# Expert dispatch by fetching: rows stored in token order, blocks gathered by index, slot data from one-hot products

## Chip, cores, metric

One core of one Trainium2 chip runs the whole program. The metric is the device time of one execution in microseconds (us), lower is better. TensorE is called PE, its weight loads PEld, VectorE DVE, ScalarE ACT, GpSimd POOL and SyncE SP.

## What is computed

Two layers over an input of 8 sequences x 512 tokens x 128 features (4,096 tokens). The first three parts (a state-space scan, two layers of local attention with a gated network, a second state-space layer) aren't touched by the change. The last part is a mixture of experts with one expert for each token:

```
x = x + layernorm(y)                      residual of the part before
xn = layernorm(x)
expert = argmax(xn @ centroids.T)         8 experts
alpha = sigmoid(affinity of that expert)
h  = layernorm(xn) * ln_g[expert] + ln_b[expert]
f  = relu(h @ w1[expert] + b1[expert]) @ w2[expert] + b2[expert]     128 -> 512 -> 128
out = x + layernorm(xn + alpha * f)
```

The layer norm of `xn` is only a scaling of the row by a second inverse deviation (`rstd2`), as its mean is zero. The output is in token order.

## The kernel before

The 4,096 tokens are 32 tiles of 128 (NT = 32). The last part, `stage3`, has two blocks with a barrier of all engines and a clearing of semaphores between them.

`stage3_dispatch` (L1727) puts the tokens in order of expert. DVE and ACT make `x`, `xn` and `rstd2` in four groups of eight tiles, into the tile `rows`, which has 259 values for each token: x, xn, alpha, the token's number (id) and rstd2 (L1691). PE transposes `xn` and multiplies by the centroids (L1883 to L1901). A chain of small DVE instructions (L1803 to L1825) then finds the expert, counts the tokens of each expert with two products of PE (L1904, L1905), and works out each token's slot: a slot is a row of a DRAM table of 39 blocks x 128 rows (BLOCKS = 32 + 7), in which each expert starts at a whole block. POOL writes the table with 32 indirect DMAs, one for each tile (L1855 to L1857), and waits until they have landed. Since some slots stay free, the table was filled before with a pad row whose id lies outside the output: `stage3_load` issues that prefill (5,050.5 KB, L1721) on SP during the part before.

`stage3_experts` (L1909) runs over the 39 blocks. SP loads block i from the table with a plain DMA (L1943) into a ring of 18 buffers. For block i, in the order in which each engine's program has them:

- ACT, turn i: `scale_row(i+2)` (L2005, waits for the load of block i+2), `copy_weights(i+2)` (L1999), half of `relu(i)` (L2014).
- PE, turn i: `transpose(i+2)` (L1951), `up(i+1)` (L1960), `down(i)` (L1973, L1975).
- DVE, turn i: `affine(i+2)` (L2037), half of `relu(i+1)` (L2045), `residual(i)` with its moments (L2053 to L2057), and `normed(i-3)` (L2065).
- POOL, for each group of three blocks: three conversions of ids (L2092), one power for three inverse deviations (L2094), then for each block: wait for `normed(i)`, add x (L2097), and store the 128 rows of the block to their tokens with an indirect DMA (L2100), which drops rows whose id is outside.

All engines run their programs strictly in order; only semaphores tie them together. The loop of POOL in the kernel before:

```
for i in range(g * TRIPLE, (g + 1) * TRIPLE):
    pool.wait_ge(S.norm, i + 1)
    step(pool, pool.tensor_tensor(res..., blk[... C_X ...], ALU.add), S.sum, i + 1)
    pool.wait_ge(S.idx, i + 1)
    pool.indirect_dma_start(out=out, ..., in_=res[:, ring(i), :], ...)
```

Of the kernel before, what the change touches and what calls it, by code (L numbers as in the profile page):

```python
# [20 lines left out]
P = 128  # L21
# [1675 lines left out]
def stage3_load(nc, ctx, dram):  # L1697

    sb = lambda n, s, t=F32: ctx.enter_context(nc.sbuf_tensor(f"s3_{n}", s, t))
    S = semaphores(nc, ctx, "w3", "small pad prefill ids " + " ".join(f"w{e}" for e in range(EXPERTS)) + " b2")  # L1700
    WS = EXPERTS + P + NT + BLOCKS + EXPERTS * NT + EXPERTS + NT
    small = sb("small", [P, WS])
    wts = sb("wts", [P, EXPERTS, EW + FF])
    b2 = sb("b2", [1, EXPERTS, D])
    pad = sb("pad", [P, ROW])
    rows = sb("rows", [P, NT, ROW])
    scratch = nc.dram_tensor("by_expert", [BLOCKS * P, ROW], F32).ap()
    loaded = [S[4 + e] for e in range(EXPERTS)]
    cols, o = {}, 0
    for name, n in (("cent", EXPERTS), ("before", P), ("thresholds", NT), ("blocks", BLOCKS), ("reset", EXPERTS * NT),  # L1710
                    ("ones", EXPERTS), ("ids", NT)):
        cols[name] = small[:, o:o + n]
        o += n
    def issue(sp, e):
        if e == 0:
            sp.dma_start(small[:, :], dram["e_small"]).then_inc(S.small, 16)
            sp.dma_start(pad[:, :], dram["e_pad"]).then_inc(S.pad, 16)
            sp.dma_start(b2[:, :, :], dram["eb2"]).then_inc(S.b2, 16)
        if e == 1:
# [7 lines left out]
def stage3_dispatch(nc, con, y, x, w, experts_of):  # L1727
# [5 lines left out]
    with ExitStack() as ctx:  # L1733
        sb = lambda n, s, t=F32: ctx.enter_context(nc.sbuf_tensor(f"d3_{n}", s, t))
        S = semaphores(nc, ctx, "d3", "ystat ymom yvar yrstd yoff ynorm xsum xstat xmom xvar xrstd xoff xnorm var2 rstd2 "
                       "nt xT aff ex own onehot count slots sent")
# [8 lines left out]
        owner, slot_f, slots = sb("owner", [P, BLOCKS]), sb("slot_f", [P, NT]), sb("slots", [P, NT], I32)  # L1745
        ps_n = ctx.enter_context(nc.psum_tensor("d3_ps_n", [P, 2, 512], F32))
        ps_a = ctx.enter_context(nc.psum_tensor("d3_ps_a", [P, 512], F32))
        ps_c = ctx.enter_context(nc.psum_tensor("d3_ps_c", [P, 512], F32))
        block = ctx.enter_context(nc.Block())
# [3 lines left out]
        affinity = ps_a[:, 0:NT * EXPERTS].rearrange("p (t e) -> p t e", e=EXPERTS)  # L1753

        @block.vector
        def _(dve):
# [43 lines left out]
            dve.tensor_copy(rows[:, :, C_ID], w["ids"]).then_inc(w["S"].ids, 1)  # L1800
# [11 lines left out]
            own(dve.reciprocal(rows[:, :, C_ALPHA], alpha[:, :]))  # L1812
# [12 lines left out]
            dve.tensor_copy(slots[:, :], slot_f[:, :]).then_inc(S.slots, 1)  # L1825
# [3 lines left out]
            own(dve.tensor_copy(experts_of, owner[0:1, :]))  # L1829

        @block.gpsimd
        def _(pool):
            def root(i, g):
                veps, done, off = ((S.yvar, S.yrstd, S.yoff), (S.xvar, S.xrstd, S.xoff))[i]
                pool.wait_ge(veps, g + 1)
                step(pool, pool.tensor_tensor(rstd[:, i, group(g)], diff[:, i, group(g)], con["mhalf"][:, 0:G], ALU.pow), done, g + 1)
                pool.tensor_tensor(offset[:, i, group(g)], mean[:, i, group(g)], rstd[:, i, group(g)], ALU.mult).then_inc(off, 1)

            def second_root(g):
                pool.wait_ge(S.var2, 3 * g + 3)  # L1840
                pool.tensor_tensor(rows[:, group(g), C_RSTD], diff[:, 1, group(g)], con["mhalf"][:, 0:G], ALU.pow).then_inc(S.rstd2, 1)
# [8 lines left out]
            pool.wait_ge(w["S"].prefill, 16)  # L1850
            pool.wait_ge(w["S"].ids, 1)
            pool.wait_ge(S.rstd2, GROUPS)
            pool.wait_ge(S.xnorm, NT)
            pool.wait_ge(S.slots, 1)
            for t in range(NT):  # L1855
                pool.indirect_dma_start(out=w["scratch"], out_offset=bass.IndirectOffsetOnAxis(ap=slots[:, t:t + 1], axis=0),
                                        in_=rows[:, t, :], in_offset=None).then_inc(S.sent, 16)  # L1857
            pool.wait_ge(S.sent, NT * 16)
# [48 lines left out]


def stage3_experts(nc, con, w, experts_of, out):  # L1909
# [3 lines left out]
    LOADS, RING = 18, 9  # L1913
    wts, loaded = w["wts"], w["loaded"]
    with ExitStack() as ctx:
        sb = lambda n, s, t=F32: ctx.enter_context(nc.sbuf_tensor(f"e3_{n}", s, t))
        S = semaphores(nc, ctx, "e3", "free wcopy xh xt xl up hidA hidV down res stat mom var rstd norm sum idx "
                       + " ".join(f"load{i}" for i in range(LOADS)) + " " + " ".join(f"store{i}" for i in range(RING)))
        loads = [S[17 + i] for i in range(LOADS)]
        stores = [S[17 + LOADS + i] for i in range(RING)]  # L1920
# [5 lines left out]
        ids = sb("ids", [P, RING], I32)  # L1926
# [9 lines left out]

        @block.sync
        def _(sp):
            for i in range(BLOCKS):
                if i >= LOADS:  # L1940
                    sp.wait_ge(S.sum, i - LOADS + 1)
                    sp.wait_ge(S.idx, i - LOADS + 1)
                sp.dma_start(blk[:, of(i), :], w["scratch"][i * P:(i + 1) * P, :]).then_inc(loads[of(i)], 16)  # L1943
# [48 lines left out]
        def _(act):  # L1992
# [8 lines left out]
            def scale_row(i):  # L2001
                act.wait_ge(loads[of(i)], (i // LOADS + 1) * 16)
                if i >= 2:
                    act.wait_ge(S.xt, i - 1)
                act.activation(xh[:, i % 2, :], blk[:, of(i), C_XN:C_XN + D], ACT.Identity,  # L2005
                               scale=blk[:, of(i), C_RSTD:C_RSTD + 1]).then_inc(S.xh, 1)
# [24 lines left out]
        def _(dve):  # L2031
# [53 lines left out]
        def _(pool):  # L2085
            for g in range(groups):
                k = ring(g * TRIPLE)
                for i in range(g * TRIPLE, (g + 1) * TRIPLE):
                    pool.wait_ge(loads[of(i)], (i // LOADS + 1) * 16)
                    if i >= RING:  # L2090
                        pool.wait_ge(stores[ring(i)], (i // RING) * 16)  # L2091
                    pool.tensor_copy(ids[:, ring(i):ring(i) + 1], blk[:, of(i), C_ID:C_ID + 1]).then_inc(S.idx, 1)  # L2092
# [14 lines left out]
def stage3(nc, con, y_tok, x_tok, w, out):  # L2107
    with ExitStack() as ctx:
        experts_of = ctx.enter_context(nc.sbuf_tensor("s3_experts_of", [1, BLOCKS], I32))
        stage3_dispatch(nc, con, y_tok, x_tok, w, experts_of[0:1, :])  # L2110
        stage3_experts(nc, con, w, experts_of, out)


def layout3(a, np):
# [6 lines left out]
    pad = np.zeros((P, ROW), f)  # L2121
    pad[:, C_ID] = NOWHERE
# [6 lines left out]
                                   np.arange(NT)[None, :].astype(f) * P + np.arange(P)[:, None].astype(f)], 1).astype(f),  # L2129
        "e_pad": pad,  # L2130
# [67 lines left out]
```

## Time and profile before

| what | us |
|---|---|
| three timed runs | 1744.88, 1743.89, 1733.26 (median 1743.89) |
| the profiled execution, its own time | 1732.27 |
| span of its profile | 1730.5 |

The span is what the profile covers; 1.8 us of the execution lie outside it. Times inside the trace are counted from the start of the span. Busy is the time in which an engine executed instructions; a timeline row gives start, duration, engine, line, operation, output<-inputs, and in brackets the idle time of the engine before it and what ended it. A landing time is from the start of an issue of a DMA until its data have landed.

### The profile page before, as it was taken

To read this page: it belongs to the slowest core of one execution; us is meant where nothing else is said; L and a number is where in the kernel's file an instruction comes from. 1 tells how busy PE (TensorE), PEld (TensorE's weight loads), DVE (VectorE), ACT (ScalarE), POOL (GpSimd) and SP (SyncE) were. 2 spreads that over 40 slices of the span, in tenths; PEclk is the share of its full clock that TensorE was granted. 3 is DMA by queue.
4 is the path that set the end of the run, shared out by engine and by line. 5 is a ranking of instruction groups with operands and counts; after the bars stand their busy time and mean duration, and the time that the engine had idled before them with its cause. 6 is when DMAs were issued, how large, how long until landed. Compare 5 with 4: busy or idle time off the path is not lost. (4 is left out here: it accounts for less than half of the span.)

```text
span 1730.5 us, 30612 instructions
## 1 busy us (share of the span) xinstructions
PE 1320.2 (76%) x9787; PEld 889.0 (51%) x9851; DVE 1208.1 (70%) x3201; ACT 990.3 (57%) x2258; POOL 710.7 (41%) x782
## 2 busy tenths in 40 slices
PE   2377788567888889898889888886389999450984
PEld 1134444335566555566656566564256666340873
DVE  5788888457888777777667888874467777730663
ACT  4755555346776776777676677774344535530551
POOL 1367777633333343333323333331222323445465
PEclk9667776778999999999999999997689989755997
DMA  2000000201111101111110111110014101003210
GB/s 56 0 0 1 1 1 1 101 16 23 29 23 23 26 20 25 29 23 29 23 26 21 26 29 23 23 26 21 0 53 123 32 16 31 2 22 116 66 53 14
DMA packets 44495, 50.78 MB, mean 29 GB/s; under 512 B 21025, under 2 KB 32163, under 8 KB 44210
## 3 DMA queue, kind: packets, MB, share of 16 engines
q1 hardware_dynamic: 41554, 42.48, 9.5%
q0 software_dynamic: 2784, 6.35, 1.1%
q8 instruction: 81, 1.33, 0.3%
q14 instruction: 76, 0.62, 0.1%
HBM read 17.15 MB, written 11.97 MB: 17 GB/s over the span
## 5 line engine op out<-in xcount | busy, mean ns | idle before, releaser
L925 ACT ACTIVATE a_prob<-a_psS,a_nmax,a_rc 128x128 f32<-128x128 f32 x512 | 192.3, 456 | 154.0 <-DVE a_nmax L1114 153.0
L759 PE MATMUL a_psA<-s_wqkv,a_hT 128*128 128x512 f32 x384 | 189.8, 632 | 21.9 <-DVE a_o L1123 11.9
L1023 POOL TENSOR_TENSOR a_qr<-a_cq,a_sq_rot 128x512 f32<-128x512 f32 x64 | 81.5, 1273 | 298.2 <-DVE a_sq_rot L1089 298.2
L1112 DVE TENSOR_REDUCE a_mraw<-a_psS 128x4 f32<-128x512 f32 x128 | 87.7, 685 | 102.6 <-PE a_psS L778 102.3
L759 PEld LDWEIGHTS a_psA<-s_wqkv,a_hT 128*128 128x128 f32 x384 | 70.7, 197 | 101.6 <-issue 76.4
L399 POOL TENSOR_TENSOR s_root<-s_ss,con_sb 128x4 f32<-128x4 f32 x104 | 104.7, 1007 | 31.7 <-DVE s_ss L356 28.1
L854 PE MATMUL a_psT<-a_fnT,s_up 128*128 128x512 f32 x192 | 97.8, 633 | 22.5 <-issue 13.4
L1026 POOL TENSOR_TENSOR a_ck<-a_ck,a_sk_rot 128x512 f32<-128x512 f32 x64 | 81.6, 1275 | 75.5 <-DVE a_sk_rot L1089 75.5
L492 PE MATMUL s_psY<-s_hC,con_sb 128*128 128x320 f32 x208 | 110.7, 641 | 0.0
L1032 POOL TENSOR_TENSOR a_krn<-a_ck,a_rc 128x512 f32<-128x512 f32 x64 | 66.7, 1042 | 101.4 <-issue 94.0
L824 PE MATMUL a_psA<-a_v_skew,a_probT 128*64 128x65 f32 x1024 | 87.0, 229 | 27.0 <-ACT a_probT L932 26.4
L446 ACT COPY s_Cs<-s_psC 128x320 f32<-128x320 f32 x104 | 44.2, 425 | 107.4 <-POOL s_hC L406 94.4
L824 PEld LDWEIGHTS a_psA<-a_v_skew,a_probT 128*64 128x64 f32 x1024 | 70.1, 139 | 67.2 <-issue 67.2
L406 POOL TENSOR_TENSOR s_hC<-s_Cs,s_h 128x320 f32<-128x320 f32 x104 | 85.1, 822 | 32.9 <-DVE s_sq L351 31.9
L386 DVE TENSOR_TENSOR_SCAN s_h<-s_dA,s_dBx 128x352 f32<-128x352 f32 x104 | 93.2, 897 | 3.8 <-DVE s_dBx L381 0.2
L474 PE MATMUL s_psS<-s_sq,w_norm_ones 128*128 128x36 f32 x208 | 52.8, 346 | 53.7 <-DVE s_sq L351 53.1
L474 PEld LDWEIGHTS s_psS<-s_sq,w_norm_ones 128*128 128x128 f32 x208 | 43.1, 255 | 94.4 <-DVE s_sq L351 92.0
L824 PE MATMUL a_psA<-a_v,a_probT 128*64 128x65 f32 x1024 | 87.8, 230 | 0.0
L932 ACT COPY a_probT<-a_psS 128x512 f32<-128x512 f32 x128 | 69.3, 603 | 27.1 <-PE a_psS L797 27.0
L1095 DVE TENSOR_REDUCE a_ss<-a_sq 128x8 f32<-128x512 f32 x128 | 81.1, 675 | 0.0
L911 ACT ACTIVATE a_sq<-a_psA 128x512 f32<-128x512 f32 x128 | 73.4, 632 | 7.6 <-PE a_psA L759 7.3
L1469 ACT ACTIVATE s_E<-s_psE 128x512 f32<-128x512 f32 x32 | 19.1, 597 | 98.8 <-PE s_psE L1387 98.8
(304 smaller groups left out, 3808.5 us busy)
## 6 DMA issues: line engine op xcount, KB each, us to landing
a_v_skew<-a_v SPq DMA_DIRECT2D x112, 130.0 KB, 2.4
by_expert<-s_pad SPq DMA_DIRECT2D x1, 5050.5 KB, 19.9
e_blk<-by_expert SPq DMA_DIRECT2D x39, 129.5 KB, 2.1
s_wts<-ew SPq DMA_DIRECT2D x8, 515.0 KB, 4.3
a_ft<-y_tok SPq DMA_DIRECT2D x16, 128.0 KB
a_ft<-y_tok SPq DMA_DIRECT2D x16, 127.0 KB
s_wqkv<-wqkv SPq DMA_DIRECT2D x1, 1536.0 KB, 9.0
s_Cs<-s_xc SPq DMA_DIRECT2D x8, 128.0 KB, 2.3
```

The lines of the kernel that those rows point to most:

```text
L386: step(dve, dve.tensor_tensor_scan(half(h[:, q, c, :], i), half(dA[:, c, :], i), half(dBx[:, q, c, :], i), 0.0, ALU.mult, ALU.add), S.h, m ...
L399: pool.tensor_tensor(root[:, i, :], ss[:, i, :], con["mhalf"][:, 0:HALF_B], ALU.pow).then_inc(S.root, 1)
L406: pool.tensor_tensor(by_chunk(hC[:, n, :]), by_chunk(Cs[:, n, :]), state_of(h[:, g % 2, :, :], n, 0), ALU.mult).then_inc(S.hC, 1)
L474: pe.matmul(psS[:, i, 0:(N + 1) * HALF_B], w["norm_ones"], flat(sq[:, i, :, :]), start=True, stop=True).then_inc(S.ones, 1)
L492: pe.matmul(psY[:, g % 2, 0:GW], con["ident"], hC[:, n, :], start=False, stop=n == N - 1).then_inc(S.Y, 1)
L759: pe.matmul(psA[:, i, :], h, w["wqkv"][:, layer(n), i, :], start=True, stop=True).then_inc(sem, 1)
L824: last = pe.matmul(psA[q:q + WINDOW, r, p * DV:(p + 1) * DV], probT[:, r, p, q:q + WINDOW], (v_skew, v)[half][:, j, 2 * p + r, :], start=T ...
L854: last = pe.matmul(psT[:, g, :], up_of(n)[:, first:first + P], fnT[:, :], start=True, stop=True)
L925: last = act.activation(prob[:, r, p, :], psS[:, r, p * P:(p + 1) * P], ACT.Exp, bias=nmax[:, r, p:p + 1], scale=rc[:, k % 4, h:h + 1])
L1023: pool.tensor_tensor(qr[:, :], cq[:, :], sq_rot[:, :], ALU.add).then_inc(S.qr, 1)
L1026: pool.tensor_tensor(ck[:, :], ck[:, :], sk_rot[:, :], ALU.add).then_inc(S.kr, 1)
L1112: step(dve, dve.tensor_reduce(mraw[:, r, :], psS[:, r, :].rearrange("p (h c) -> p h c", h=PAIRS), AX.X, ALU.max, negate=True), S.mraw, 2 * ...
```

## The change

The rows go to DRAM in token order (no id, alpha or rstd2 in them, so 256 values for each token), with four plain DMAs of SP, one for each group of eight tiles, as soon as the group's `xn` is done. There is no prefill. In place of the 32 indirect stores, the dispatch works out for each slot which token it holds: DVE splits the slot number into block and lane, builds two one-hot arrays (`hot_block`, 39 values for each token; `hot_lane`, 128 values for each token), multiplies the first by the token's number + 1, by alpha and by rstd2 (`items`, three instructions), and PE sums the products of the two over the 32 tiles into one PSUM tile of 128 lanes x 117 values. DVE turns that into `to_slot` (alpha and rstd2 by slot), `source` (token to fetch) and `target` (token to store to).

In the experts' block SP does nothing. POOL fetches each block with an indirect DMA from the table in token order: six blocks ahead of the loop (FETCHED = 6), and then block i+6 in turn i, ahead of the wait for `normed(i)`. The conversions of ids are gone.

```
 stage3_load
-            sp.wait_ge(S.pad, 16)
-            sp.dma_start(scratch.rearrange("(i p) w -> p i w", p=P), spread(pad[:, :], 1, BLOCKS)).then_inc(S.prefill, 16)

 stage3_dispatch
+            for g in range(GROUPS):
+                sp.wait_ge(S.xnorm, (g + 1) * G)
+                sp.dma_start(by_token[:, group(g), :], rows[:, group(g), :]).then_inc(S.sent, 16)
+            sp.wait_ge(S.sent, GROUPS * 16)
...
-            dve.tensor_copy(slots[:, :], slot_f[:, :]).then_inc(S.slots, 1)
+            own(dve.tensor_scalar(begin, slot_f, 1.0 / P, 0.5 / P - 0.5, ALU.mult, ALU.add))
+            own(dve.tensor_scalar(begin, begin, ROUND, None, ALU.add))
+            own(dve.tensor_scalar(begin, begin, -ROUND, float(P), ALU.add, ALU.mult))
+            own(dve.tensor_tensor(lane, slot_f, begin, ALU.subtract))
+            own(dve.tensor_tensor(hot_block, spread(begin, 2, BLOCKS), spread(w["starts"], 1, NT), ALU.is_equal))
+            dve.tensor_tensor(items[:, :, ID1, :], hot_block, spread(w["ids"], 2, BLOCKS), ALU.mult).then_inc(S.items, 1)
...
+            for g in range(GROUPS):
+                dve.tensor_tensor(hot_lane[:, group(g), :], spread(lane[:, group(g)], 2, P), spread(w["lanes"], 1, G),
+                                  ALU.is_equal).then_inc(S.lanes, 1)
             (past, owner, experts_of as before)
+            dve.wait_ge(S.placed, 1)
+            dve.tensor_copy(to_slot, placed[:, ALPHA:ITEMS, :])
+            dve.tensor_scalar(source, placed[:, ID1, :], -1.0, 0.0, ALU.add, ALU.max)
+            own(dve.tensor_scalar(free, placed[:, ID1, :], 0.0, float(NOWHERE), ALU.is_equal, ALU.mult))
+            own(dve.scalar_tensor_tensor(out=target, in0=placed[:, ID1, :], scalar=-1.0, in1=free, op0=ALU.add, op1=ALU.add))
...
-            for t in range(NT):
-                pool.indirect_dma_start(out=w["scratch"], out_offset=..., in_=rows[:, t, :]).then_inc(S.sent, 16)
-            pool.wait_ge(S.sent, NT * 16)
...
+            pe.wait_ge(S.items, ITEMS)
+            for t in range(NT):
+                if t % G == 0:
+                    pe.wait_ge(S.lanes, t // G + 1)
+                last = pe.matmul(ps_i[:, 0:ITEMS * BLOCKS], hot_lane[:, t, :], items[:, t, :, :], start=t == 0, stop=t == NT - 1)

 stage3_experts
-                sp.dma_start(blk[:, of(i), :], w["scratch"][i * P:(i + 1) * P, :]).then_inc(loads[of(i)], 16)
...
+            def fetch(i):
+                if i >= LOADS:
+                    pool.wait_ge(S.sum, i - LOADS + 1)
+                pool.indirect_dma_start(out=blk[:, of(i), :], out_offset=None, in_=w["scratch"],
+                                        in_offset=bass.IndirectOffsetOnAxis(ap=source[:, i:i + 1], axis=0)).then_inc(loads[of(i)], 16)
+            for i in range(FETCHED):
+                fetch(i)
             for g in range(groups):
...
                 pool.wait_ge(S.var, g + 1)
...
                 for i in range(g * TRIPLE, (g + 1) * TRIPLE):
+                    if i + FETCHED < BLOCKS:
+                        fetch(i + FETCHED)
                     pool.wait_ge(S.norm, i + 1)
...
```

## Rows read from the trace of the kernel before

**Rows 1.** The page: busy time of each engine, and the chain that ended last.
```profile
PE 1320.2 (76%) x9787; PEld 889.0 (51%) x9851; DVE 1208.1 (70%) x3201; ACT 990.3 (57%) x2258; POOL 710.7 (41%) x782
...
POOL 4%; issue 3%; PE 1%; DMA 0%; POOLq 0%; ACT 0%; DVE 0%; ACTq 0%
```
**Rows 2.** Windows (bounds, length, busy us of each engine, granted clock, DMA share, GB/s).
```profile
1530.00:1537.00 7.00, 6.93 (x34) 6.84 (x34) 0.03 (x1) 1.17 (x2) 0.00 (x0) 0.50 0.01 2
...
1547.17:1587.56 40.39, 0.00 (x0) 0.00 (x0) 0.09 (x1) 0.00 (x0) 30.94 (x32) 0.50 0.29 102
...
1608.19:1717.00 108.81, 89.32 (x665) 78.66 (x663) 72.23 (x263) 49.19 (x133) 68.92 (x122) 0.96 0.16 47
```
**Rows 3.** The indirect stores of the dispatch, L1856: ns min/median/max, first and last start.
```profile
L1856 POOL DMA_INDIRECT by_expert<-s_rows,d_slots x32: 956/960/1195, 1547.2 to 1586.6; - x32
...
DMA to landing us min/median/max: 2.4/2.6/3.0
```
**Rows 4.** Timeline of POOL over one group of three blocks in the experts' part.
```profile
1645.45 0.42 POOL L2092 CAST e_ids<-e_blk 128x1 int32<-128x1 f32 x3
1645.83 0.88 POOL L2094 TENSOR_TENSOR e_rstd<-e_veps,con_sb 128x3 f32<-128x3 f32 x1
1647.25 0.45 POOL L2097 TENSOR_TENSOR e_res<-e_res,e_blk 128x128 f32<-128x128 f32 x1 [0.54 <-DVE e_res L2065]
1648.51 1.05 POOL L2100 DMA_INDIRECT out<-e_res,e_ids  x1 [0.81 <-POOL e_res L2097]
...
1654.08 0.43 POOL L2092 CAST e_ids<-e_blk 128x1 int32<-128x1 f32 x3
```
**Rows 5.** Timeline at the start of the experts' part, all engines.
```profile
1592.94 31.62 SPq L1943 DMA_DIRECT2D e_blk<-by_expert  x23
...
1595.15 0.40 ACT L2005 ACTIVATE e_xh<-e_blk 128x128 f32<-128x128 f32 x1 [57.49 <-DMA e_blk<-by_expert]
...
1595.69 0.45 PE L1951 MATMUL e_ps_t<-con_sb,e_xh 128*128 128x128 f32 x1 [54.18 <-ACT e_xh L2005]
...
1597.30 2.04 PE L1960 MATMUL e_ps_u<-e_xl,e_up_w 128*128 128x128 f32 x8
...
1602.14 1.06 PE L1960 MATMUL e_ps_u<-e_xl,e_up_w 128*128 128x128 f32 x8
```
**Rows 6.** Timeline of DVE: instructions of 1024, 256 and 32 values for each partition.
```profile
1503.92 1.23 DVE L1789 TENSOR_TENSOR s_rows<-x_tok,y_tok 128x1024 f32<-128x1024 f32 x1
...
1537.43 0.42 DVE L1804 TENSOR_TENSOR d_score<-d_ps_a,d_top 128x256 f32<-128x256 f32 x1
...
1546.06 0.18 DVE L1825 CAST d_slots<-d_slot_f 128x32 int32<-128x32 f32 x1
```
**Rows 7.** Timeline of DVE at the barrier between the part before and the dispatch.
```profile
1495.13 1.84 DVE L1783 BATCH_NORM_STATS2 d_stats<-y_tok 128x6 f32<-128x128 f32 x9 [1.03 <-PEq L33]
```
**Rows 8.** The indirect stores of the experts' part, L2100: ns min/median/max, starts, landing.
```profile
L2100 POOL DMA_INDIRECT out<-e_res,e_ids x39: 989/990/1056, 1614.0 to 1722.3; - x39
...
DMA to landing us min/median/max: 2.1/2.3/3.8
```
**Rows 9.** Timeline of the experts' part: the first power, and one block's way.
```profile
1608.19 0.88 POOL L2094 TENSOR_TENSOR e_rstd<-e_veps,con_sb 128x3 f32<-128x3 f32 x1 [12.01 <-DVE e_veps L2061]
...
1609.36 0.33 PE L1951 MATMUL e_ps_t<-con_sb,e_xh 128*128 128x128 f32 x1
...
1611.93 0.35 DVE L2053 SCALAR_TENSOR_TENSOR e_res<-e_ps_d,e_blk 128x128 f32<-128x128 f32 x1 [0.34 <-PE e_ps_d L1975]
...
1612.86 0.34 DVE L2065 TENSOR_SCALAR e_res<-e_res,e_moments,e_rstd 128x128 f32<-128x128 f32 x1
```
**Rows 10.** Timeline at the end: the sum of the last block.
```profile
1721.06 0.43 POOL L2097 TENSOR_TENSOR e_res<-e_res,e_blk 128x128 f32<-128x128 f32 x1
```
**Rows 11.** Windows of the first part's scan: bounds, length, busy us, granted clock.
```profile
108.00:112.00 4.00, 2.38 (x12) 1.44 (x12) 3.66 (x11) 2.09 (x5) 3.27 (x5) 1.00 0.00 0
...
128.00:132.00 4.00, 4.00 (x11) 2.00 (x12) 3.34 (x11) 2.13 (x4) 3.22 (x5) 0.50 0.00 0
```

More of the change, by code:

```diff
@@ L1699, in stage3_load @@
     sb = lambda n, s, t=F32: ctx.enter_context(nc.sbuf_tensor(f"s3_{n}", s, t))
-    S = semaphores(nc, ctx, "w3", "small pad prefill ids " + " ".join(f"w{e}" for e in range(EXPERTS)) + " b2")
-    WS = EXPERTS + P + NT + BLOCKS + EXPERTS * NT + EXPERTS + NT
+    S = semaphores(nc, ctx, "w3", "small " + " ".join(f"w{e}" for e in range(EXPERTS)) + " b2")
+    WS = EXPERTS + P + NT + 2 * BLOCKS + EXPERTS * NT + EXPERTS + NT + P
     small = sb("small", [P, WS])
@@ L1704, in stage3_load @@
     b2 = sb("b2", [1, EXPERTS, D])
-    pad = sb("pad", [P, ROW])
     rows = sb("rows", [P, NT, ROW])
-    scratch = nc.dram_tensor("by_expert", [BLOCKS * P, ROW], F32).ap()
-    loaded = [S[4 + e] for e in range(EXPERTS)]
+    scratch = nc.dram_tensor("by_token", [NT * P, ROW], F32).ap()
+    loaded = [S[1 + e] for e in range(EXPERTS)]
     cols, o = {}, 0
     for name, n in (("cent", EXPERTS), ("before", P), ("thresholds", NT), ("blocks", BLOCKS), ("reset", EXPERTS * NT),
-                    ("ones", EXPERTS), ("ids", NT)):
+                    ("ones", EXPERTS), ("ids", NT), ("starts", BLOCKS), ("lanes", P)):
         cols[name] = small[:, o:o + n]
@@ L1735, in stage3_dispatch @@
         S = semaphores(nc, ctx, "d3", "ystat ymom yvar yrstd yoff ynorm xsum xstat xmom xvar xrstd xoff xnorm var2 rstd2 "
-                       "nt xT aff ex own onehot count slots sent")
+                       "nt xT aff ex own onehot count lanes items placed sent")
         stats = sb("stats", [P, 2, NT, 6])
@@ L1744, in stage3_dispatch @@
         past = sb("past", [P, BLOCKS, EXPERTS - 1])
-        owner, slot_f, slots = sb("owner", [P, BLOCKS]), sb("slot_f", [P, NT]), sb("slots", [P, NT], I32)
+        owner, slot_f, lane, begin = sb("owner", [P, BLOCKS]), sb("slot_f", [P, NT]), sb("lane", [P, NT]), sb("begin", [P, NT])
+        inv_alpha, rstd2 = sb("inv_alpha", [P, NT]), sb("rstd2", [P, NT])
+        hot_lane, hot_block = sb("hot_lane", [P, NT, P]), sb("hot_block", [P, NT, BLOCKS])
+        items = sb("items", [P, NT, ITEMS, BLOCKS])
+        free = sb("free", [P, BLOCKS])
         ps_n = ctx.enter_context(nc.psum_tensor("d3_ps_n", [P, 2, 512], F32))
@@ L1753, in stage3_dispatch, with _ @@
         affinity = ps_a[:, 0:NT * EXPERTS].rearrange("p (t e) -> p t e", e=EXPERTS)
+        @block.sync
+        def _(sp):
+            by_token = w["scratch"].rearrange("(t p) w -> p t w", p=P)
+            for g in range(GROUPS):
+                sp.wait_ge(S.xnorm, (g + 1) * G)
+                sp.dma_start(by_token[:, group(g), :], rows[:, group(g), :]).then_inc(S.sent, 16)
+            sp.wait_ge(S.sent, GROUPS * 16)
         @block.vector
@@ L1811, in _ @@
             dve.wait_ge(S.count, 1)
-            own(dve.reciprocal(rows[:, :, C_ALPHA], alpha[:, :]))
+            own(dve.reciprocal(inv_alpha[:, :], alpha[:, :]))
             own(dve.tensor_tensor_scan(upto[:, :, :].rearrange("p e t -> p (e t)"), w["reset"],
@@ L1824, in _ @@
             own(dve.tensor_reduce(slot_f[:, :], e_by_t(place[:, :, :]), AX.X, ALU.add))
-            dve.tensor_copy(slots[:, :], slot_f[:, :]).then_inc(S.slots, 1)
+            own(dve.tensor_scalar(begin[:, :], slot_f[:, :], 1.0 / P, 0.5 / P - 0.5, ALU.mult, ALU.add))
+            own(dve.tensor_scalar(begin[:, :], begin[:, :], ROUND, None, ALU.add))
+            own(dve.tensor_scalar(begin[:, :], begin[:, :], -ROUND, float(P), ALU.add, ALU.mult))
+            own(dve.tensor_tensor(lane[:, :], slot_f[:, :], begin[:, :], ALU.subtract))
+            own(dve.tensor_tensor(hot_block[:, :, :], spread(begin[:, :], 2, BLOCKS), spread(w["starts"], 1, NT), ALU.is_equal))
+            dve.tensor_tensor(items[:, :, ID1, :], hot_block[:, :, :], spread(w["ids"], 2, BLOCKS), ALU.mult).then_inc(S.items, 1)
+            dve.tensor_tensor(items[:, :, ALPHA, :], hot_block[:, :, :], spread(inv_alpha[:, :], 2, BLOCKS), ALU.mult).then_inc(S.items, 1)
+            dve.wait_ge(S.rstd2, GROUPS)
+            dve.tensor_tensor(items[:, :, RSTD, :], hot_block[:, :, :], spread(rstd2[:, :], 2, BLOCKS), ALU.mult).then_inc(S.items, 1)
+            for g in range(GROUPS):
+                dve.tensor_tensor(hot_lane[:, group(g), :], spread(lane[:, group(g)], 2, P), spread(w["lanes"], 1, G),
+                                  ALU.is_equal).then_inc(S.lanes, 1)
             own(dve.tensor_tensor(past[:, :, :], spread(w["blocks"], 2, EXPERTS - 1), spread(ends[:, 0:EXPERTS - 1], 1, BLOCKS),
@@ L1829, in _ @@
             own(dve.tensor_copy(experts_of, owner[0:1, :]))
+            dve.wait_ge(S.placed, 1)
+            dve.tensor_copy(to_slot[:, :, :], placed[:, ALPHA:ITEMS, :])
+            dve.tensor_scalar(source[:, :], placed[:, ID1, :], -1.0, 0.0, ALU.add, ALU.max)
+            own(dve.tensor_scalar(free[:, :], placed[:, ID1, :], 0.0, float(NOWHERE), ALU.is_equal, ALU.mult))
+            own(dve.scalar_tensor_tensor(out=target[:, :], in0=placed[:, ID1, :], scalar=-1.0, in1=free[:, :], op0=ALU.add, op1=ALU.add))
         @block.gpsimd
@@ L1840, in second_root @@
                 pool.wait_ge(S.var2, 3 * g + 3)
-                pool.tensor_tensor(rows[:, group(g), C_RSTD], diff[:, 1, group(g)], con["mhalf"][:, 0:G], ALU.pow).then_inc(S.rstd2, 1)
+                pool.tensor_tensor(rstd2[:, group(g)], diff[:, 1, group(g)], con["mhalf"][:, 0:G], ALU.pow).then_inc(S.rstd2, 1)
             for g in range(GROUPS):
@@ L1906, in _, with stage3_experts @@
                       skip_group_check=True).then_inc(S.count, 1)
-def stage3_experts(nc, con, w, experts_of, out):
-    LOADS, RING = 18, 9
+            pe.wait_ge(S.items, ITEMS)
+            for t in range(NT):
+                if t % G == 0:
+                    pe.wait_ge(S.lanes, t // G + 1)
+                last = pe.matmul(ps_i[:, 0:ITEMS * BLOCKS], hot_lane[:, t, :], items[:, t, :, :].rearrange("p v i -> p (v i)"),
+                                 start=t == 0, stop=t == NT - 1)
+            last.then_inc(S.placed, 1)
+def stage3_experts(nc, con, w, experts_of, to_slot, source, target, out):
+    LOADS, RING, FETCHED = 18, 9, 6
     wts, loaded = w["wts"], w["loaded"]
@@ L1916, in stage3_experts @@
         sb = lambda n, s, t=F32: ctx.enter_context(nc.sbuf_tensor(f"e3_{n}", s, t))
-        S = semaphores(nc, ctx, "e3", "free wcopy xh xt xl up hidA hidV down res stat mom var rstd norm sum idx "
+        S = semaphores(nc, ctx, "e3", "free wcopy xh xt xl up hidA hidV down res stat mom var rstd norm sum "
                        + " ".join(f"load{i}" for i in range(LOADS)) + " " + " ".join(f"store{i}" for i in range(RING)))
-        loads = [S[17 + i] for i in range(LOADS)]
-        stores = [S[17 + LOADS + i] for i in range(RING)]
+        loads = [S[16 + i] for i in range(LOADS)]
+        stores = [S[16 + LOADS + i] for i in range(RING)]
         blk = sb("blk", [P, LOADS, ROW])
@@ L1935, in stage3_experts @@
         of, ring = (lambda i: i % LOADS), (lambda i: i % RING)
[L1937 to L1942, printed above, removed]
-                sp.dma_start(blk[:, of(i), :], w["scratch"][i * P:(i + 1) * P, :]).then_inc(loads[of(i)], 16)
         @block.tensor
@@ L2005, in scale_row @@
                 act.activation(xh[:, i % 2, :], blk[:, of(i), C_XN:C_XN + D], ACT.Identity,
-                               scale=blk[:, of(i), C_RSTD:C_RSTD + 1]).then_inc(S.xh, 1)
+                               scale=to_slot[:, RSTD - ALPHA, i:i + 1]).then_inc(S.xh, 1)
             def relu(i):
@@ L2085, in _ @@
         def _(pool):
+            def fetch(i):
[5 more added lines that the diff above has]
+                fetch(i)
             for g in range(groups):
                 k = ring(g * TRIPLE)
[L2088 to L2092, printed above, removed]
                 pool.wait_ge(S.var, g + 1)
@@ L2109, in stage3 @@
         experts_of = ctx.enter_context(nc.sbuf_tensor("s3_experts_of", [1, BLOCKS], I32))
-        stage3_dispatch(nc, con, y_tok, x_tok, w, experts_of[0:1, :])
-        stage3_experts(nc, con, w, experts_of, out)
+        to_slot = ctx.enter_context(nc.sbuf_tensor("s3_to_slot", [P, 2, BLOCKS], F32))
+        source, target = (ctx.enter_context(nc.sbuf_tensor(f"s3_{n}", [P, BLOCKS], I32)) for n in ("source", "target"))
+        stage3_dispatch(nc, con, y_tok, x_tok, w, experts_of[0:1, :], to_slot, source, target)
+        stage3_experts(nc, con, w, experts_of, to_slot, source, target, out)
 def layout3(a, np):
@@ L2120, in layout3 @@
     reset[:, 0] = 0
-    pad = np.zeros((P, ROW), f)
-    pad[:, C_ID] = NOWHERE
     return {
@@ L2128, in layout3 @@
                                    row(np.arange(BLOCKS)), row(reset), row(np.ones(EXPERTS)),
-                                   np.arange(NT)[None, :].astype(f) * P + np.arange(P)[:, None].astype(f)], 1).astype(f),
-        "e_pad": pad,
+                                   np.arange(NT)[None, :].astype(f) * P + np.arange(P)[:, None].astype(f) + 1, row(np.arange(BLOCKS) * P),
+                                   row(np.arange(P))], 1).astype(f),
     }
```

24 lines of the change are left out of this document (8 added, 16 removed).

## The prediction, made before the result was known

> **What bounds the kernel now.** I read the page first (busy engines and the chain), then windows over the last part, then the timelines of POOL and of all engines in it. The page shows PE busy for 76% of the span and POOL for 41%, yet POOL heads the chain that ended last [rows 1]: the last part isn't bound as the rest is. The windows show two stages [rows 2]. From 1547.2 to 1587.6 only POOL works, on the dispatch's stores: 32 of them start between 1547.2 and 1586.6 [rows 3], so 1.27 us each, 0.96 us of instruction and 0.31 us of gap. Nothing lies beside them. From 1608.2 to 1717 the experts run, PE busy 89 of 109 us and POOL 69. PE looks fuller, but one group of three blocks takes 1654.08 - 1645.45 = 8.63 us, and POOL's row is closed in it [rows 4]: conversions, power, a wait of 0.54 for DVE, then for each block the sum, 0.8 us until the store may start, and 1.0 us of store. The gap of 0.8 us ahead of a store is POOL's wait for the sum that it has just made itself; it is no slack, as POOL's program has nothing else to do in it. So POOL bounds both stages, and the change takes 32 indirect DMAs from the one and gives 39 to the other.
>
> **The dispatch.** Gone: the stores, from their release at 1546.2 to the last landing at 1586.6 + 2.6 = 1589.2 [rows 3], and what followed until SP's first load at 1592.94 [rows 5], 3.7 us.
> Added on DVE, behind the slots' sum, which ends at about 1546.0. A small instruction takes 0.18, 256 values 0.42, 1024 values 1.23 [rows 6]: 0.15 plus 1.05 ns for each value. Four small ones make 0.8 us; `hot_block` (32 x 39 = 1248 values) 1.5; three `items` of the same size, back to back, 4.2; the first `hot_lane` (1024 values) 1.2. PE may start at 1546.0 + 7.7 = 1553.7. The other three `hot_lane` and the owners (as before) take DVE to about 1558 and lie beside PE.
> PE: 32 products of 117 columns, two records each as every float32 product here. Eight records of 128 columns took 2.04 us at the half clock and 1.06 at the full one [rows 5], so 0.255 and 0.133 each. In the experts' start the clock rose between these two rows, with PE at work throughout. I take the first 16 records at the lower level, 4.1 us, and 48 x 0.133 = 6.4 us behind them: PE ends at 1564.2. Bounds: all at full clock 8.5 us, all at half 16.3. In the affinities' stretch PE was full for 7 us and stayed at 0.50 [rows 2], but with products of 8 columns; the expert products are nearest in width, so I take their case.
> Four small instructions of DVE (`to_slot` has 78 values) end the dispatch at 1565.0.
> The barrier: 3.7 us behind the stores, 1.03 us at the entry to the dispatch, where no DMA was open [rows 7]. I take 2.7, between the two. POOL's first fetch starts at 1567.7 and lands, by the stores' 2.4 to 3.0 [rows 3] and their slower first instruction (1.2 us), 2.7 us later: ACT starts on block 0 at 1570.4 instead of 1595.15. **Gain 24.8 us** (bounds 17 to 28).
> The four plain DMAs write 4.2 MB. The stores' stretch moved 102 GB/s without being bound by DMA [rows 2]; even at that rate they take 41 us, from the first group's `xn` near 1514 to 1555, ahead of 1565. Cost nothing; without that cover, what is left over of them. The prefill's disappearance frees DMA during the part before, and nothing there waited for it: I count 0.
>
> **The experts: POOL's own work.** Each turn gains a fetch. Nearest rows: the stores, 0.96 + 0.31 us in the dispatch [rows 3], 0.99 to 1.06 beside a busy DVE [rows 8]. A turn then costs fetch 1.27 + sum 0.45 + wait 0.80 + store 1.0 = 3.5 us; a group adds the power, 0.9, and loses the conversions, 0.42, and the wait for DVE, 0.54, which now lies under a fetch. That is 11.5 us a group against 8.63. By POOL's work alone the part grows by 11 x 2.9 = 31.5 us, the last six blocks having no fetch. Below: if a gather cost POOL only a conversion's time, about nothing. The first six fetches (7.6 us) lie under the first blocks, since POOL had idled 12 us ahead of its first power at 1608.19 [rows 9].
>
> **The experts: a loop that closes.** This is the step on which I rest the forecast. Before, loads ran up to 18 blocks ahead. Now POOL issues fetch(j+6) ahead of its wait for `normed(j)`. And `normed(j)` stands in DVE's turn j+3, behind `residual(j+3)`, which needs `down(j+3)`; in PE's turn j+3 `transpose(j+5)` stands ahead of it, and that needs block j+5. So sum(j) cannot start before fetch(j+5) has landed and travelled through ACT, PE, DVE. And behind POOL's wait for `normed(j)` stand, in order, the sum, the store and fetch(j+7), for which ACT's scaling waits with its copies and relus queued behind it. Of the six blocks of lead, five are used up by program order; one remains. The way, from the issue of a fetch to the sum it frees:
> - landing 2.5, between the two kinds of stores' medians, 2.6 and 2.3 [rows 3, 8];
> - ACT's scaling until PE starts to transpose: 1595.69 - 1595.15 = 0.54 [rows 5];
> - transpose, up, down, until the residual starts: 1611.93 - 1609.36 = 2.57 [rows 9], at full clock;
> - residual, moments, normed: 1612.86 + 0.34 - 1611.93 = 1.27, and 0.1 to POOL (the power's wait of 0.54 [rows 4] holds a normed of 0.35 and two such hand-overs).
> Sum 7.0 us. The next fetch on this string starts one sum, wait and store after the sum freed: 0.45 + 0.80 + 1.0 + 0.3 = 2.5 us. Sum(j) thus follows sum(j-2) by 9.5 us, plus 0.9 where a power lies between (one step in three). Two strings interleave: **4.9 us a block**, against 2.88 before and 3.8 by POOL's work. POOL would be idle for a quarter of the time and PE for 2 of every 5 us. Bounds of the landing: 2.1 to 3.8 [rows 8], so 4.7 to 5.6 us a block.
> The sum, from ACT's start A: power(0) ends at 1608.19 + 0.88 - 1595.15 = 13.9 behind it, fetch(6) starts at A + 14.2, sum(1) 7.0 later at A + 21.2. Sum(33) is the last that waits for a fetch: 16 steps of 9.53 and 5 powers of 0.9, so A + 178.2. From sum(33) to sum(38) I keep 13.4 us, five turns of before with two powers, and from sum(38) to the end 1730.5 - 1721.06 = 9.4 [rows 10]. End: A + 201.0. Before it was 1730.5 - 1595.15 = A + 135.4. **Loss 65.6 us.**
>
> **PE's clock.** The experts' stretch had 0.96 of it [rows 2]. The scan is the stretch with PE filled to 60%: it stood at 1.00 for some us and at 0.50 for others [rows 11]. At the lower level transpose, up and down take about 2.6 us more [rows 5], 1.3 a block. I take the lower level for a third of 33 blocks: **14 us** (bounds 0 and 43).
>
> The total: -24.8 + 65.6 + 14 = +54.8. Against the profiled execution, 1732.3 (span 1730.5 and 1.8 outside), that gives 1787. The median shown is 11.6 us higher; two of three runs lie there, in which case it would be 1799. My durations are the profiled run's and I stay at 1787, with the other in the range.
>
> One more thing speaks against work moved to POOL, its neighbour DVE. The trace's stores took 0.99 to 1.06 us beside a busy DVE and 0.96 with DVE idle [rows 3, 8], so a busy DVE costs at most 0.1 each.
> The Trainium skill, "SBUF — State Buffer", section "SBUF: two separate sides", says that while DVE runs an instruction in a two-port mode, POOL can't write the descriptors of its DMAs until DVE ends. By that rule a fetch could wait for one DVE instruction, at most 0.42 us here, which as an estimate would make the total up to 7 us higher; the trace so far shows a fraction of it.
>
> **The rivals.**
> - *POOL's work alone sets the pace.* For it: POOL's row was closed before. Against: it needs the way of 7.0 us to be under 5.1, and the part without the landing is already 4.5. By the step below, s = 3.8 gives +4, so 1736.
> - *The lower clock throughout.* For it: the gaps. Against: at that level PE's row is nearly full, which raised the clock at the experts' start. +41 + 43, so 1816.
> - *Faster.* The place is the fetch, the price its time on POOL and its landing. With a step of s us a block the end is A + 38.5 + 33 s (201.0 at 4.92); it equals the time before, at A + 135.4 + 24.8, where s = 3.7, and is 1% below it at 3.2. With a gather that cost POOL 0.3 us, and a lead that hid its landing, s would be 2.9 as before and the time 1706. Against: the lead is one block by program order.
> - *Slow fetches* (a fetch of 128 rows lands far later than a store, its rows being scattered reads): with 4 us in place of 2.5, 0.75 more a block, so 1812.
>
> **How the numbers follow.** Forecast with a part at the lower clock (1765 to 1805) 0.58; lower clock throughout or a slow landing 0.24; POOL's work alone 0.13; faster 0.05. Leaving out the faster case and most of POOL's, the range is 1748 to 1828; the likeliest case alone 1765 to 1805. About 1% is what a measurement here can tell. Faster by over 1% 0.05; within 1% (POOL's case, mostly) 0.13; slower 0.82.
>
> **What the new profile would show.** Right: ACT's first scaling near 1570; 39 fetches of about 1 us on POOL; from the second block on POOL idle ahead of its sums, released by DVE's normed; ACT idle ahead of its scaling, released by a DMA; some 14 to 16 us for three blocks; PE's clock between 0.5 and 1.0 there. Wrong: sums that follow the fetch at once with 11.5 us for three blocks; fetches far from 1 us or landing far from 2.5; PE's one-hot products over 12 us.

## The result, and the profile after

The changed kernel takes 1825.61 us (median of 4, 1817.45 to 1827.41) beside 1738.58 us of the kernel before (median of 4): ratio 1.0496, 95% interval 1.0455 to 1.0538, so 5% slower. The profiled execution took 1824.4 us with a span of 1822.3, 91.8 us more than before.

The page of the changed kernel: busy times, and the chain that ended last by engine and by line.

```profile
PE 1401.7 (77%) x9915; PEld 955.2 (52%) x9915; DVE 1224.5 (67%) x3215; ACT 993.9 (55%) x2258; POOL 714.1 (39%) x750
...
PE 5%; DMA 3%; POOL 2%; issue 1%; DVE 1%; ACT 0%; POOLq 0%; SPq 0%
```

POOL headed this chain before [rows 1]. Now PE and a DMA stand ahead of it, and PE is busy for 81 us more, although only the 32 one-hot products (64 records, 10.25 us) are new. The trace before lacks 64 matmul records (9787 beside 9851 weight loads), too few to explain the rest. That is the first hint: the same products run longer.

Timeline of the dispatch and of the first blocks, all engines.

```profile
1551.26 0.58 DVE L1834 TENSOR_REDUCE d_slot_f<-d_place 128x32 f32<-128x256 f32 x1
...
1552.75 1.46 DVE L1839 TENSOR_TENSOR d_hot_block<-d_begin,s_small 128x1248 f32<-128x1248 f32 x1
...
1558.36 4.62 DVE L1845 TENSOR_TENSOR d_hot_lane<-d_lane,s_small 128x1024 f32<-128x1024 f32 x4
...
1559.72 10.25 PE L1928 MATMUL d_ps_i<-d_items,d_hot_lane 128*128 128x117 f32 x64 [12.37 <-DVE d_hot_lane L1845]
...
1570.56 0.20 DVE L1855 SCALAR_TENSOR_TENSOR s_target<-d_ps_i,d_free 128x39 int32<-128x39 f32 x1
1572.59 1.19 POOL L2104 DMA_INDIRECT e_blk<-by_token,s_source  x1 [40.63 <-SPq L1939]
...
1575.70 0.40 ACT L2020 ACTIVATE e_xh<-e_blk,s_to_slot 128x128 f32<-128x128 f32 x1 [32.22 <-DMA e_blk<-by_token,s_source]
```

From the end of the slots' sum (1551.84) to the last small instruction of DVE (1570.76) are 18.9 us, and to ACT's first scaling 23.9. Before, the same stretch took 49.1 (1546.02 to 1595.15 [rows 5]), from the end of this row:

```profile
1545.44 0.58 DVE L1824 TENSOR_REDUCE d_slot_f<-d_place 128x32 f32<-128x256 f32 x1
```

The dispatch gives 25.3 us. The slots' sum ends 5.8 us later in this execution than before. In the ten profiles of the experiments it ends between 0.3 us earlier and 8.3 us later than before, 2.5 us later in one that has the dispatch of before; so I don't put it down to the change.

The rest is the experts' part: 246.6 us from ACT's first scaling to the end, against 135.4 before, so 111.2 us lost. The chain that ended last runs through it like this (start us, duration us, what):

```profile
1638.95 2.80 DMA e_blk<-by_token,s_source
...
1641.77 0.41 ACT e_xh L2020
...
1642.22 0.47 PE e_ps_t L1966
1642.69 1.78 PE e_ps_u L1975 x8
1644.47 1.71 PE e_ps_d L1988 x8
1646.18 0.74 PE e_ps_d L1990 x2
...
1646.94 0.36 DVE e_res L2068
...
1647.87 0.36 DVE e_res L2080
...
1648.31 0.46 POOL e_res L2117
...
1649.59 1.02 POOL out L2119
...
1650.91 2.84 DMA e_blk<-by_token,s_source
```

The reader is to see a circle. A fetch lands, and ACT scales the block and PE transposes it. Behind that transpose, by program order, stand PE's up and down of the two blocks before it, and behind these DVE's residual and the normed of a block three further back. This frees a sum on POOL, and behind the sum and the store POOL issues the next fetch of the same chain: 11.96 us for two blocks. What closes the circle is the order of the programs, not one block's own way. PE's parts of it (1.78, 1.71, 0.74) are those of the lower clock. Waits of the stretch 1600 to 1785 (waiter, releaser, total us, times, longest):

```profile
ACT e_xh L2020 <- DMA e_blk<-by_token,s_source: 125.2, 30, 7.1
POOL e_res L2117 <- DVE e_res L2080: 70.3, 26, 5.5
```

The ring is closed by waits on both sides: ACT for the fetch, POOL for DVE. Before, the one group of POOL shown had a single wait of 0.54 for DVE in 8.63 us [rows 4]. The fetches, and the sums of the 39 blocks (ns min/median/max, first and last start):

```profile
L2104 POOL DMA_INDIRECT e_blk<-by_token,s_source x39: 946/969/1192, 1572.6 to 1785.0; - x39
...
DMA to landing us min/median/max: 2.7/2.8/3.7
```
```profile
L2117 POOL TENSOR_TENSOR e_res<-e_res,e_blk x39: 443/451/487, 1592.6 to 1810.1; 128x128 f32<-128x128 f32 x39
```

From the first sum to the last are 217.5 us for 38 steps, 5.72 us each; up to the sum of block 33, the last that waits for a fetch (at 1795.19), it is 6.14. Before it was 110.2 us, 2.90 each, from this row to the last sum [rows 10]:

```profile
1610.83 0.46 POOL L2097 TENSOR_TENSOR e_res<-e_res,e_blk 128x128 f32<-128x128 f32 x1 [1.75 <-DVE e_res L2065]
```

Below, "a step" is the first sum to the last, by 38. Where the loop itself is meant, I give the step up to the sum of block 33, by 33; the expectations' 6.1 is of that kind.

A window over most of it (bounds, length, busy us of PE, PEld, DVE, ACT, POOL, granted clock, DMA share, GB/s):

```profile
1593.00:1790.00 197.00, 132.28 (x612) 117.81 (x613) 69.83 (x235) 50.66 (x131) 89.39 (x109) 0.68 0.11 32
```

The clock stands at 0.68, against 0.96 before [rows 2]. With only two levels that is the lower one for (1 - 0.68) / 0.5 = 64% of the stretch.

### The profile page after: what moved, and what is told of

Same layout as the page of the kernel before. It is cut to its first block and busy times, and to the rows that moved or that the text cites. A ratio compares the mean times of both kernels' runs of the same rounds, so it can differ in the third digit from the quotient of the medians.

```text
span 1822.3 us, 30660 instructions
## 1 busy us (share of the span) xinstructions
PE 1401.7 (77%) x9915; PEld 955.2 (52%) x9915; DVE 1224.5 (67%) x3215; ACT 993.9 (55%) x2258; POOL 714.1 (39%) x750
## 5 line engine op out<-in xcount | busy, mean ns | idle before, releaser
L2020 ACT ACTIVATE e_xh<-e_blk,s_to_slot 128x128 f32<-128x128 f32 x39 | 15.6, 401 | 173.5 <-DMA e_blk<-by_token,s_source 173.5
L824 PE MATMUL a_psA<-a_v_skew,a_probT 128*64 128x65 f32 x1024 | 86.6, 228 | 27.1 <-ACT a_probT L932 26.5
L474 PEld LDWEIGHTS s_psS<-s_sq,w_norm_ones 128*128 128x128 f32 x208 | 43.4, 257 | 91.8 <-DVE s_sq L351 89.3
```

The costliest lines, as they stand in the source:

```text
L474: pe.matmul(psS[:, i, 0:(N + 1) * HALF_B], w["norm_ones"], flat(sq[:, i, :, :]), start=True, stop=True).then_inc(S.ones, 1)
L824: last = pe.matmul(psA[q:q + WINDOW, r, p * DV:(p + 1) * DV], probT[:, r, p, q:q + WINDOW], (v_skew, v)[half][:, j, 2 * p + r, :], start=T ...
```

## The experiments

Theory: the change leaves one block of real lead, which closes a loop; PE's idle time in that loop brings the lower clock, a second cost. Rivals: gathers are slow as such, or POOL's added work is what takes the time.

**Twelve blocks ahead.**

```
-    LOADS, RING, FETCHED = 18, 9, 6
+    LOADS, RING, FETCHED = 18, 9, 12
```


> Twelve blocks fetched ahead instead of six, nothing else. Theory (one block of real lead closes a loop through POOL, DMA, ACT, PE, DVE): the loop opens, POOL's own work sets the pace at 3.8 us a block instead of the 6.1 measured, PE's clock goes back to about 1.0, and the time falls by some 77 us, to the time before +0 to +8 us (ratio 1.00). Rival (a gather is slow as such, or POOL's share is what takes the time): no change, ratio 1.05, 6.1 us a block.

Measured: 1738.44 us, ratio to the kernel before 1.0019 (1.0000 to 1.0039). One number of the kernel takes away all of the loss. The step is 3.57 us: 3.88 in the first 26 steps, which have a fetch, and 2.90 in the last 12, which haven't. POOL's row is closed again; its timeline for one turn:

```profile
1634.01 0.47 POOL L2117 TENSOR_TENSOR e_res<-e_res,e_blk 128x128 f32<-128x128 f32 x1
1635.31 1.02 POOL L2119 DMA_INDIRECT out<-e_res,s_target  x1 [0.83 <-POOL e_res L2117]
1636.63 0.97 POOL L2104 DMA_INDIRECT e_blk<-by_token,s_source  x1 [0.30 <-issue]
1637.63 0.47 POOL L2117 TENSOR_TENSOR e_res<-e_res,e_blk 128x128 f32<-128x128 f32 x1
```

3.62 us from sum to sum, with no wait but POOL's own. The fetches are the same instructions with the same landing (median 2.8), so they aren't slow as such. The clock didn't go back to about 1.0, as I had expected: it stood at 0.77 in the window 1600 to 1660.

**Seven ahead**, and **five ahead**: the same line with 7 and with 5.

> Seven fetched ahead instead of six: three strings instead of two. Theory: the way (3.4 landing until ACT starts, 4.5 through ACT, PE, DVE at full clock) plus 2.8 to the next fetch, by three, is 3.6 us at full clock and 4.4 at the lower one, so 3.8 to 4.4 us a block, 55 to 77 us less than the changed kernel. If instead each block of lead hides only its own share of the landing, some 1 us a block, 33 us less. Rival (gather slow as such): no change.

Measured: 1750.35 us, ratio 1.0093 (1.0076 to 1.0110), step 3.90. One more block of lead gives back 75 us of the 87 by the times, 70 by the ratios.

> Five fetched ahead instead of six: one string. Theory: a block takes the whole way, 3.4 + 4.5 + 2.8 = 10.7 us at full clock and 13.3 at the lower, so 150 to 235 us more than the changed kernel, near 2000. Rival (gather slow as such, lead of no weight): no change.

Measured: 2031.39 us, ratio 1.1711 (1.1688 to 1.1735), step 10.9, near the 2000 expected. Up to the sum of block 33 the steps with five, six and seven blocks are 12.10, 6.14 and 4.10. From one fetch to the next fetch on its string, the three traces show in the mean 12.07, 12.09 and 12.31 us: one way, divided by one, two and three strings. With twelve blocks POOL's own work is reached, 3.9 for a turn with a fetch. That no reading of "a fetch costs so much" gives.

**Plain loads.** POOL's fetches out, and plain loads of SP in their place. They load the tiles in token order, so the gathering is left out, and the rows aren't those of the slots:

```
+                if i >= LOADS:
+                    sp.wait_ge(S.sum, i - LOADS + 1)
+                t = i % NT
+                sp.dma_start(blk[:, of(i), :], w["scratch"][t * P:(t + 1) * P, :]).then_inc(loads[of(i)], 16)
```


> The changed dispatch, with SP loading blocks by plain DMAs as before (tile i modulo 32 in token order, so the gathering itself is left out and the rows are not those of the slots); POOL fetches nothing. It shows the dispatch's gain alone. Theory: 25 us less in the dispatch, and 5 us less in the experts' part for the conversions that are gone: 1738 - 30 = 1708, ratio 0.983, 2.75 us a block. Rival (the new dispatch costs as much as it saves, the writes in token order or the larger constants slow something): ratio 1.0.

Measured: 1702.45 us, ratio 0.9820 (0.9801 to 0.9840), step 2.76. From the slots' sum to ACT's first scaling are 21.6 us against 49.1 before, and the steps give another 5. The dispatch's gain is real and stands alone.

**The lead alone, in the kernel before.** Table, dispatch and plain loads of before, POOL untouched:

```
-                if i >= LOADS:
-                    sp.wait_ge(S.sum, i - LOADS + 1)
-                    sp.wait_ge(S.idx, i - LOADS + 1)
+                if i >= 7:
+                    sp.wait_ge(S.sum, i - 6)
+                    sp.wait_ge(S.idx, i - 6)
```


> The kernel before, untouched but for SP's loads, which wait for the sum of seven blocks earlier instead of eighteen: as little lead as the change has, with plain loads, table and dispatch of before, and nothing added to POOL. Theory (the lead alone costs): a sum 0.45, landing 2.1 and 4.5 through ACT, PE, DVE, by two strings, is 3.6 us a block instead of 2.9: 20 to 25 us slower, ratio 1.013, more if the clock falls. Rival (POOL's fetches are what costs): no change, ratio 1.00.

Measured: 1777.47 us, ratio 1.0247 (1.0230 to 1.0264), step 4.18. The sign is the theory's: without a gather, too short a lead costs 43 us. The size is twice what I expected. The window shows why, in part:

```profile
1620.00:1740.00 120.00, 101.87 (x528) 87.53 (x527) 59.02 (x206) 43.18 (x112) 50.58 (x91) 0.75 0.16 45
```

The clock fell to 0.75, and my 3.6 us was worked out at full clock. Its 4.5 us through the engines also holds a stretch that is longer in a loop than I took it, as the runs on the clock will show.

**Is the clock a cost of its own?** More products of PE into unused columns, in the changed kernel with its six blocks of lead:

```
                 down(i, e)
+                for f in range(4):
+                    pe.matmul(ps_u[:, 2 * (i % 2), 2 * P:3 * P], con["ident"], con["ones"], start=True, stop=True, ...)
```


> The changed kernel with four more products of PE behind each block's down (128 columns each, 1.06 us a block at full clock, into unused columns; their result isn't used). Six blocks of lead as in the change. Theory (the lower clock is a second cost that the loop brings about): PE is filled to some 80%, the clock stays near 1.0, and the loop runs at (3.4 + 4.5 + 2.8 + 0.3) / 2 = 5.5 us a block instead of 6.1, 20 us less than the changed kernel. Rival (the clock isn't on the loop's way, the loop is DMA and POOL alone): the products add nothing or up to 1 us a block.

Measured: 1811.10 us, ratio 1.0429 (1.0406 to 1.0453), step 5.46. Less than the changed kernel with more work in it, but the clock came only to 0.83, and the expected 20 us weren't reached: up to the sum of block 33 the step is 5.86, against 6.14 in the changed kernel and 5.5 expected. With eight in place of four:

> As warm_pe, with eight more products behind each down instead of four (2.1 us a block at full clock; result not used). With four, a block took 5.46 us instead of 5.72 and the clock stood at 0.83 instead of 0.68. Theory (the clock is part of the loop): it rises further, to 0.95 or more, and a block takes 5.1 to 5.3 us, 5 to 12 us less than warm_pe. Rival (the products now stand in the way of the next transpose and eat what the clock gives): no change or more than warm_pe.

Measured: 1803.95 us, ratio 1.0378 (1.0333 to 1.0422), step 5.12, in the range expected. Windows of the two, four products first:

```profile
1600.00:1700.00 100.00, 80.61 (x464) 70.60 (x464) 37.77 (x126) 26.38 (x68) 47.38 (x58) 0.83 0.11 33
```
```profile
1600.00:1700.00 100.00, 89.78 (x651) 78.53 (x652) 40.88 (x136) 29.15 (x76) 51.51 (x62) 1.00 0.12 36
```

Clock 0.68, 0.83, 1.00 and steps 5.72, 5.46, 5.12: the clock is part of the loop and worth at least 0.6 us a block, 23 us.

What is left is the loop at full clock, and it is longer than the 4.9 of the prediction: up to the sum of block 33 the step is 5.42. The way's parts in the mean, with the prediction's own in brackets: from the fetch to ACT's scaling 2.95 (2.5), to the transpose 0.52 (0.54), to the residual 3.12 (2.57), to the sum 1.36 (1.37), to the next fetch of the string 2.85 with the powers (2.85). That is 10.8, by two 5.4. The part that I had too short, in one turn:

```profile
1686.05 0.33 PE L1966 MATMUL e_ps_t<-con_sb,e_xh 128*128 128x128 f32 x1 [0.48 <-ACT e_xh L2023]
...
1686.84 0.62 ACT L2032 ACTIVATE e_hid<-e_ps_u,e_up_w 128x128 f32<-128x128 f32 x2
...
1687.61 1.15 PE L1988 MATMUL e_ps_d<-s_wts,e_hid 128*128 x8 [0.22 <-ACT e_hid L2032]
...
1689.21 0.35 DVE L2071 SCALAR_TENSOR_TENSOR e_res<-e_ps_d,s_to_slot,e_blk 128x128 f32<-128x128 f32 x1 [1.18 <-PE e_ps_d L1990]
```

From transpose to residual are 3.16 us. PE's down waits for ACT's relu, which stands in ACT's program behind the scaling that waited for the fetch, and behind the copy of the weights. In the row of before [rows 9] ACT was far enough ahead for PE's down to follow its up at once, hence 2.57. The changed kernel shows 3.17 too where it ran at full clock (block 9: 1611.58 to 1614.75).

**What POOL's closed row costs at twelve ahead.** The fetch into the wait for the sum:

```
-                    if i + FETCHED < BLOCKS:
-                        fetch(i + FETCHED)
                     pool.wait_ge(S.norm, i + 1)
-                    step(pool, pool.tensor_tensor(res..., blk..., ALU.add), S.sum, i + 1)
+                    pool.tensor_tensor(res..., blk..., ALU.add).then_inc(S.sum, 1)
+                    if i + FETCHED < BLOCKS:
+                        fetch(i + FETCHED)
+                    pool.wait_ge(S.sum, i + 1)
```


> Twelve blocks ahead, and the fetch put between the sum and the store, so that it lies in the 0.8 us in which POOL waits for its own sum. Theory (POOL's row is closed at this lead, 3.8 us a turn): a turn is sum 0.45, fetch 1.27, store 1.3, so 3.0, and 3.3 with the power's share; 27 turns have a fetch: 13 to 21 us less than with twelve ahead alone, ratio 0.991 to the kernel before. Rival (PE or DVE sets the pace there): no change, ratio 1.00.

Measured: 1728.31 us, ratio 0.9976 (0.9962 to 0.9990), step 3.31. It gives 10 us beside twelve ahead by the times and 7 by the ratios, less than the 13 to 21 expected. A turn with no power in it fell from 3.62 to 2.96 as worked out, but ahead of the group's first sum POOL now waits 0.5 for DVE again:

```profile
1636.34 1.02 POOL L2120 DMA_INDIRECT out<-e_res,s_target  x1 [0.30 <-issue]
1637.34 0.93 POOL L2112 TENSOR_TENSOR e_rstd<-e_veps,con_sb 128x3 f32<-128x3 f32 x1
1638.81 0.45 POOL L2115 TENSOR_TENSOR e_res<-e_res,e_blk 128x128 f32<-128x128 f32 x1 [0.53 <-DVE e_res L2080]
```

**The sum on DVE**, twelve ahead:

```
-                dve.tensor_scalar(res..., ALU.subtract, ALU.mult).then_inc(S.norm, 1)
+                step(dve, dve.tensor_scalar(res..., ALU.subtract, ALU.mult), S.norm, i + 1)
+                dve.tensor_tensor(res[:, ring(i), :], res[:, ring(i), :], blk[:, of(i), C_X:C_X + D], ALU.add).then_inc(S.sum, 1)
...
-                    pool.wait_ge(S.norm, i + 1)
-                    step(pool, pool.tensor_tensor(...), S.sum, i + 1)
+                    pool.wait_ge(S.sum, i + 1)
```


> Twelve blocks ahead, and the addition of x moved from POOL to DVE, behind normed. Theory (POOL's row is closed): POOL's turn is two DMAs, 2.6 us, and 2.9 with the power's share; DVE's turn grows to 2.7, PE's is 2.5. So 2.9 to 3.1 us a block instead of 3.8, 23 to 30 us less than with twelve ahead alone, ratio 0.984 to the kernel before. Rival (something else holds the pace at 3.8): ratio 1.00.

Measured: 1708.59 us, ratio 0.9858 (0.9842 to 0.9875), step 2.74. This beats both kernels. The same edit without the change:

> The kernel before with the addition of x moved from POOL to DVE, all else as it was: what of sum_on_dve's gain (ratio 0.986) needs the change at all. Theory: POOL's turn falls from 2.9 to 1.8 us, then PE and DVE set the pace at 2.5 to 2.75 us a block instead of 2.9, so 6 to 14 us less than the kernel before, ratio 0.992 to 0.996; the rest of sum_on_dve's gain is the new dispatch's. Rival (moving the sum does all of it): ratio 0.986 here too.

Measured: 1730.40 us, ratio 0.9940 (0.9903 to 0.9978), step 2.72. Both now run at the same pace, and 1725.0 - 1703.5 = 21.5 us is left between them by the two profiled spans. From the slots' sum to ACT's first scaling are 49.0 and 23.4 us, so the dispatch gives 25.6. From there on the one with the change takes 5.0 us longer, 1.0 of it ahead of the first normed, 0.8 between the first and the last, and 3.2 behind. Its slots' sum ends 0.9 earlier, and 25.6 - 5.0 + 0.9 is the 21.5.

## Why the prediction was right, and what it mis-sized

**The dispatch: right.** 25.3 us gained against 24.8; DVE and PE took 18.9 us against 19.0, PE's products 10.25 against 10.5 (its lower and its full level both in it, clock 0.71). Two small errors cancel in part, which is luck: the barrier to the first fetch took 1.8 us and not 2.7, and ACT began 3.1 us behind that fetch's start and not 2.7. The plain loads show the gain alone.

**POOL's work: right.** A fetch costs 0.97 us and a gap of 0.30, as the stores did. With twelve ahead the pace was what I had for the rival "POOL's work alone": 3.8 us a block, against 3.88 for the steps with a fetch. I gave +4 us for it, and the run showed a ratio of 1.0019, some 3 us. As a forecast for six blocks of lead that rival was wrong.

**The loop: right as a mechanism, too short in two of its parts.** The five, seven and twelve blocks, and the kernel before with seven, each move as it says. What POOL does between a sum and the next fetch held to 0.01 us. The stretch from transpose to residual didn't: I took 2.57 from a row in which ACT was ahead of PE [rows 9], and in the loop, where ACT has just waited for the fetch, it is 3.17 at full clock. The landing was 2.8 in the median instead of 2.5, and some fetches landed later (3.7 us for the one at 1643.35), so that in the mean 3.53 us go by from a fetch to its transpose, where I had 3.04. Why these landed late no run shows.

**The clock: mis-sized.** I took the lower level for a third of the blocks, at 1.3 us a block, 14 us. It held for 64% of the stretch. At that level 4.72 us go by from the transpose to the residual (1642.22 to 1646.94), against 3.17 at the full one, so 0.8 a block. In the mean it is 4.26, which makes some 18 us of lower clock as an estimate; warm_pe_twice gained 23, knock-on waits and all. So the share was too low and the price too high.

**The total** was forecast at 1787 and came out at 1825.6, inside 1748 to 1828 but at its edge, and above the likeliest case's own 1765 to 1805. The range reached that far for the sake of two rivals, the lower clock throughout and slow fetches, and each came true only in part. That the result is still inside is in part luck. In the profiled execution 91.8 us were added where 54.8 were forecast. Of the 37 missing, 5.8 lie ahead of the slots' sum. The experts' part took 111.2 us more, where 79.6 were forecast. Of these 31.6, as estimates from the means above (each by two, 33 times), some 10 are the stretch from transpose to residual at full clock, 8 the landing (its median and the late ones), 4 the clock, and 1 the way from residual to sum; 4 are the end (27.1 us behind the sum of block 33 instead of 22.8) and 1 the start. Some 3 us stay open.

**The weighed rule.** Fetches took 0.97 us in the median and 1.19 at most, the latter being the first, with DVE idle. So these durations show nothing of a POOL that waits for DVE's ports; what delayed the late landings stays open. The rule of the Trainium skill, "SBUF — State Buffer", section "SBUF: two separate sides", concerns instructions of DVE in a two-port mode; no run here shows such an effect.

## What to carry to other kernels

When a transfer moves from a queue that runs far ahead to an engine that works in turn with the data, count how many steps of its lead are used up by the program order of the engines behind it. Here six blocks were five and one: with the way W from one fetch's issue to the issue that it lets go, and n blocks of real lead, a step takes W / (n + 1), and it costs nothing only below the slowest engine's own work. Don't take the parts of W from a stretch in which the engines run ahead of each other: behind a late block they wait for each other in turn (here 3.17 us instead of 2.57). Then look what the new idle time does to PE's clock: it made W longer here. An indirect DMA took 1.3 us of POOL for 128 rows here, however little POOL seemed busy; put it where POOL would wait for itself, or take other work off POOL.

## What was not expected of the hardware

The clock stood at 0.68 of full over 197 us with PE busy for 67% of them, and at 0.77 in a stretch of lead12 with PE busy for 52.4 of 60 us. It stood at 1.00 in warm_pe_twice with PE busy for 90%, and in sum_on_dve with 87% (52.3 of 60). The busy share doesn't stand for the work done, as the same products are busy for longer at the lower level. Adding useless products made the program faster, 1825.6 to 1804.0 us.
